# Key projections moved to a bank of the turned scores, values projected last, and the expert loop written out

**Profile.** One profiled execution on the slowest core, in us unless ns is written; L12 is line 12 of the kernel. 1 busy time (PEld: TensorE's weight loads), 2 busy tenths in 40 slices (PEclk: granted clock), 3 DMA queues, 4 the chain that ended last, 5 costly groups with the idle time before them and its releaser, 6 DMA issues. The chain is left out here.

```text
span 2914.5 us, 83626 instructions
## 1 busy us (share of the span) xinstructions
PE 2676.4 (92%) x31036; PEld 2291.7 (79%) x31037; DVE 1690.8 (58%) x4767; ACT 1075.5 (37%) x2855; POOL 1397.2 (48%) x2080
## 2 busy tenths in 40 slices
PE   7998887888866999999999999999957999999998
PEld 7997775577735778877787778777846999999998
DVE  2106886687843777777777777777752333333332
ACT  0115554456523444444444444444411111111111
POOL 4402333144312666666666666666653444444443
PEclk9999999999987999999999999999968999999999
DMA  7880000000000111111111111111116655655553
GB/s 224 257 246 7 0 0 1 2 0 0 1 20 20 45 40 39 53 53 51 44 53 53 49 42 49 45 45 35 42 36 219 195 191 190 194 195 197 192 191 103
DMA packets 152219, 249.02 MB, mean 85 GB/s; under 512 B 47420, under 2 KB 111945, under 8 KB 152003
## 3 DMA queue, kind: packets, MB, share of 16 engines
q1 hardware_dynamic: 90290, 101.62, 12.0%
q10 hardware_dynamic: 35360, 99.89, 10.7%
q0 software_dynamic: 26352, 44.60, 4.4%
HBM read 185.06 MB, written 65.69 MB: 86 GB/s over the span
## 5 line engine op out<-in xcount | busy, mean ns | idle before, releaser
L1355 POOL DMA_INDIRECT out<-m_ob,m_ids x153 | 158.8, 1038 | 353.3 <-DVE m_ob L1497 348.3
L1388 ACT ACTIVATE m_hidT<-m_u 128x384 f32<-128x384 f32 x153 | 75.2, 492 | 485.5 <-PE m_u L1440 485.5
L1485 DVE TENSOR_SCALAR m_hidT<-m_u 128x384 f32<-128x384 f32 x153 | 85.3, 558 | 277.8 <-PE m_u L1440 277.8
L1434 PE MATMUL m_u<-m_xa,m_wi 128*128 128x128 f32 x1836 | 232.2, 277 | 1.6 <-ACT m_xa L1392 1.6
L1434 PEld LDWEIGHTS m_u<-m_xa,m_wi 128*128 128x128 f32 x1836 | 227.2, 193 | 2.2 <-issue 2.2
L813 POOL DMA_INDIRECT expert_table<-f_tid_i,f_slot x192 | 193.7, 1009 | 58.5 <-issue 53.3
L822 POOL TENSOR_SCALAR f_ob<-f_rt 99x192 f32<-99x192 f32 x192 | 155.6, 820 | 90.5 <-DVE f_rt L1238 90.4
L967 PE MATMUL f_quad<-f_wv,f_xT 128*99 128x256 f32 (+1 forms) x768 | 196.7, 391 | 0.0
L538 DVE TENSOR_REDUCE t_top<-t_scores 77x12 f32<-77x924 f32 x128 | 138.9, 1085 | 94.7 <-PE t_scores L420 94.7
L799 POOL TENSOR_TENSOR f_rs<-f_ve,f_minus_half 99x3 f32<-99x3 f32 x64 | 55.3, 864 | 280.3 <-DVE f_ve L1183 280.3
L1454 PE MATMUL m_y<-g_wo_low,m_hidT 128*128 x918 | 175.9, 328 | 10.1 <-DMA m_wo_high<-in_wo 9.4
(11 more groups left out here) (255 smaller groups left out, 7032.3 us busy)
## 6 DMA issues: line engine op xcount, KB each, us to landing
m_wi<-in_wi ACTq DMA_DIRECT2D x153, 576.0 KB
t_patches<-in_patches SPq DMA_DIRECT2D x49, 768.0 KB, 5.4
token_rows<-f_rt SPq DMA_DIRECT2D x64, 150.0 KB
token_rows<-f_rt SPq DMA_DIRECT2D x64, 148.5 KB
image_rows<-t_image ACTq DMA_DIRECT2D x49, 192.0 KB, 5.3
f_image<-image_rows SPq DMA_DIRECT2D x128, 73.5 KB
token_rows<-f_rt SPq DMA_DIRECT2D x64, 116.7 KB
out<-f_ob SPq DMA_DIRECT2D x64, 74.2 KB
```

What stands on the lines that cost most here:

```text
L1355: pool.indirect_dma_start(out=out.rearrange("b t n -> (b t) n"), out_offset=bass.IndirectOffsetOnAxis(ap=idt[:, p:p + 1], axis=0), in_=ob[ ...
L1434: pe.matmul(ps_u[f // HC][:, c * TILE:(c + 1) * TILE], wi[:, w, f * 128:(f + 1) * 128], xa[:], start=(c == 0), stop=False, skip_group_chec ...
```

**Old kernel.**

| what | before |
|---|---|
| median of three runs | 2917.21 us |
| profiled execution, its own time | 2916.36 us |
| span of its trace | 2914.5 us |
| TensorE matmuls busy | 2676.4 us (92%) |
| VectorE busy | 1690.8 us (58%) |
| ScalarE busy | 1075.5 us (37%) |
| GpSimd busy | 1397.2 us (48%) |
| TensorE busy in 292 to 560 us (text layer 1) | 228.25 us, granted clock 0.97 |
| TensorE busy in 640 to 910 us (text layer 2) | 204.06 us, granted clock 0.90 |
| TensorE busy in 2300 to 2900 us (experts) | 600.00 us, granted clock 1.00 |

**Reference program.**

```python
# text, 64 sequences of 77 tokens, 12 heads of 16, two layers
q, k, v = jnp.split(h, 3, axis=-1)               # 64 columns each
Q = split_heads(jax.nn.relu(q @ Wq + bq))
K = split_heads(jax.nn.relu(k @ Wk + bk))
V = split_heads(jax.nn.relu(v @ Wv + bv))
scores = jnp.einsum('bqhd,bkhd->bhqk', Q, K) * scale
attn = jax.nn.softmax(scores, axis=-1)
o = jnp.einsum('bhqk,bkhd->bqhd', attn, V).reshape(B, S, D)
t = batchnorm(h + o, g1, b1)
h = batchnorm(t + (t @ Wf + bf), g2, b2)
# experts, 16 of them
h = jax.nn.relu(jnp.einsum('becd,edf->becf', expert_in, wi))
expert_out = jnp.einsum('becf,efd->becd', h, wo)
```

**Patch.** Keys are projected into the first bank of the turned scores (`ps_pt`) instead of the bank of the outputs. Queries and keys of the next pair are projected first in the even turn, ahead of the scores; the values of the present pair are projected last in the even turn. The second half of the heads is turned first, so that the first bank is written after the key copy. ScalarE's order follows, with the output copy one turn later. TensorE's expert loop is written out for all tiles. The core of the diff:

```diff
             def k_relu(pair, par):
...
-                    a = act.activation(k_sb[:, par, c, :], ps_k[:, 2 * c * TXT:2 * (c + 1) * TXT], ACT.Relu,
+                    a = act.activation(k_sb[:, par, c, :], ps_pt[:, 0, 2 * c * TXT:2 * (c + 1) * TXT], ACT.Relu,
...
             def turn(b, n, pair, k, quad):          # ScalarE
                 if k % 2 == 0 and has(b, 2):
                     k_relu(pair + 1, 1 - k // 2)
+                if k % 2 == 1 and has(b, 0):
+                    v_relu(n - 1, (k + 3) % 4)
+                if has(b, -3):
+                    take_o(n - 3, (k + 1) % 2)
+                if k % 2 == 0 and has(b, 2):
+                    q_relu(pair + 1, 1 - k // 2)
                 if has(b, -1):
                     exp(n - 1, (k + 3) % 4)
-                if k % 2 == 0 and has(b, 2):
-                    q_relu(pair + 1, 1 - k // 2)
-                if k % 2 == 1 and has(b, 1):
-                    v_relu(n + 1, (k + 1) % 4)
-                if has(b, -2):
-                    take_o(n - 2, k % 2)
...
-                    mm = pe.matmul(ps_k[:, t], wqk[SLICE:128, c, :], hqk[SLICE:128, par, :], start=True, stop=True)
+                    mm = pe.matmul(ps_pt[:, 0, t], wqk[SLICE:128, c, :], hqk[SLICE:128, par, :], start=True, stop=True)
...
-            def turn_scores(par):
-                for c in range(3):
-                    for r in range(4):
-                        head = 4 * c + r
-                        mm = pe.transpose(...)
+            def turn_scores(par, keys):
+                for head in (6, 7, 8, 9, 10, 11, 0, 1, 2, 3, 4, 5):
+                    c, r = head // 4, head % 4
+                    if head == 0 and keys is not None:
+                        pe.wait_ge(k_made, keys)
+                    mm = pe.transpose(...)
...
             def turn(b, n, pair, k, quad):          # TensorE
+                if k % 2 == 0 and has(b, 2):
+                    if has(b, -2):
+                        pe.wait_ge(v_made, 2 * pair)
+                        pe.wait_ge(exp_done, n - 1)
+                    else:
+                        pe.wait_ge(q_made, pair + 1)
+                        pe.wait_ge(k_made, pair + 1)
+                    project(pair + 1, 1 - k // 2)
+                    if not has(b, -1):
+                        keep_busy(4)
                 if has(b, 0):
...
                     scores(k)
-                if k % 2 == 0 and has(b, 2):
-                    pe.wait_ge(v_made, 2 * pair + 2)
-                    if has(b, -3):
-                        pe.wait_ge(inverted, n - 2)
-                        pe.wait_ge(o_out, n - 2)
-                    project(pair + 1, 1 - k // 2)
...
-                    turn_scores((k + 1) % 2)
+                    turn_scores((k + 1) % 2, pair + 2 if k % 2 == 0 and has(b, 2) else None)
...
-                    if k % 2 == 0 and has(b, 2):
-                        pe.wait_ge(k_made, pair + 2)
+                    if k % 2 == 0:
+                        pe.wait_ge(v_made, 2 * pair)
                     mix((k + 2) % 4)
-                if k % 2 == 1 and has(b, 1):
-                    pe.wait_ge(q_made, pair + 2)
-                    project_v(1 - k // 2)
+                if k % 2 == 0 and has(b, 0):
+                    pe.wait_ge(q_made, pair + (2 if has(b, 2) else 1))
+                    project_v(k // 2)
...
-            for k in range(18):
-                cycle(k, 0, k)
-            with pe.Fori(1, 8) as j:
-                for k in range(18):
-                    cycle(18 * j + k, j, k)
-            for t in range(144, TILES - 2):
-                cycle(t, 8, t - 144)
+            for t in range(TILES - 2):
+                cycle(t, t // 18, t % 18)
```

More of the change, by code:

```diff
@@ L348, in _ @@
                 k_relu(pair0, 0)
-                v_relu(n0, 0)
                 turns(act, layer, turn)
@@ L412, in keep_busy @@
                 for _ in range(n):
-                    pe.matmul(ps_pt[:, 0, 0:2 * D], ident[:], wf[:].rearrange("p c d -> p (c d)"), start=True, stop=True)
+                    pe.matmul(ps_pt[:, 1, 0:2 * D], ident[:], wf[:].rearrange("p c d -> p (c d)"), start=True, stop=True)
             def scores(k):
@@ L422, in scores @@
                 mm.then_inc(scored, 1)
-            def turn_scores(par):
-                for c in range(3):
-                    for r in range(4):
-                        head = 4 * c + r
-                        mm = pe.transpose(ps_pt[0:TXT, head // 6, (head % 6) * TXT:(head % 6 + 1) * TXT], lowered[0:TXT, par, r, c, :],
-                                          ident[0:TXT, 0:TXT])
+            def turn_scores(par, keys):
[3 more added lines that the diff above has]
+                        pe.wait_ge(k_made, keys)
+                    mm = pe.transpose(ps_pt[0:TXT, head // 6, (head % 6) * TXT:(head % 6 + 1) * TXT], lowered[0:TXT, par, r, c, :],
+                                      ident[0:TXT, 0:TXT])
                 mm.then_inc(turned, 1)
@@ L454, in turn @@
                     scores(k)
-                if k % 2 == 0 and has(b, 2):
-                    pe.wait_ge(v_made, 2 * pair + 2)
-                    if has(b, -3):
-                        pe.wait_ge(inverted, n - 2)
-                        pe.wait_ge(o_out, n - 2)
-                    project(pair + 1, 1 - k // 2)
-                    if not has(b, -1):
-                        keep_busy(4)
                 if has(b, -1):
@@ L484, in _ @@
                 project(layer * PAIRS, 0)
-                pe.wait_ge(q_made, layer * PAIRS + 1)
-                project_v(0)
                 turns(pe, layer, turn)
```

**After the run.** Run time went down by 1.1%.

The changed kernel takes 2884.38 us (median of four runs, 2882.51 to 2885.16) against 2916.77 us for the kernel before on the same chip. The ratio is 0.9889 with a 95% interval of 0.9872 to 0.9906: faster by 32.4 us, inside the range that was given, and 7.4 us slower than the single value of 2877 us.

What follows compares the result with a forecast made beforehand. The prediction took TensorE, running almost without a gap, to bound the text attention: 2917 us, less 43.5 us of waits, plus 4 us for lost staging slack, gives about 2877 us, with a range of 2861 to 2895 us.

Steps and rivals of the forecast that it cites:

- The main cause: Text attention: TensorE runs almost without a gap, and the change removes its waits before the query/key projection, 0.89 and 0.53 us.
- The main term: Text attention, both layers: waits before the projection (35.8 us) and the mix (7.7 us) go, so 43.5 us can come off.
- The estimate of about 7 us for a pair: Text attention, projection to projection: 7.63 us less waits of 0.53 and 0.15 us leaves about 7 us.
- what was taken off the gain: Text attention: staging on GpSimd loses its 1.83 us slack and ends about when the projection wants to start; 4 us lost.
- The loop written out: Experts: writing out the loop changes nothing, as tiles follow each other 4.52 us apart with TensorE never idle.
- The prediction's way to a slower kernel: Experts: TensorE waits for written-out instructions, 0.5 us for each of 126 tiles, 63 us, giving 2940 us; chance of slower 0.06.

**Why the prediction was right, and where its sum missed.**

**The main cause, as predicted.** The change makes the kernel faster, 2884.4 us against 2916.8 us, because TensorE bounds the text attention (busy 182.6 of 185 us in a steady stretch after) and no longer stands still before the projection of queries and keys. Before, that projection wrote the bank from which ScalarE was copying the mixed outputs; in 23 pairs TensorE waited 16.2 us for that copy and 3.5 us for the key copy. After, 2.4 us of waiting remain in the same stretch, and a pair takes 7.09 us instead of 7.87 us.

**It takes both parts of the change.** The prediction counted on the new bank and the new place together, and the runs bear this out. With the new bank alone (and the second half of the heads turned first) the kernel took 2909.1 us: TensorE then waited 0.48 us for the key copy before it could turn the second six heads into the same bank. With the new order alone it took 3065.7 us: the projection then waited 1.8 us a pair for the outputs that had just been mixed, and the clock fell as well. The Trainium skill, PSUM — Partial Sum Buffer, section "PSUM bank collisions raise a hardware error", asks for semaphores by bank and 32-partition quadrant and not by address. The wait of 0.48 us is by bank: the first of the six heads goes to columns that only the first of the three key copies reads, and TensorE waits for the last. No run here shows a collision itself.

**The main term came out right by luck.** It was put at 43.5 us, the idle time before the projection (35.8 us) and before the mix (7.7 us), as the sum over the two layers. But the rows that gave it begin at 300 us, when the first layer had been running since 228 us; they hold 54 of the 64 projections, and over both layers these waits take 49.5 us (40.5 and 9.0 us). Nor does all idle time go: in the 28 steady intervals of each layer the two waits took 48.2 us, and 5.1 us of idle time stay before the projection, for which the profile shows no releaser. The difference of 43.1 us agrees with the 43.6 us by which these intervals became shorter, so the mechanism holds. That 43.5 lies so close is two misses that cancel. The estimate of about 7 us for a pair was met: 7.00 and 7.17 us alternate.

**The step that failed is what was taken off the gain.** The prediction took off 4 us because the staging copies on GpSimd were to end about when the projection wants to start. They do come close, 0.35 to 0.60 us ahead, but nothing waits for them: the idle time that stays lies before the projections with the larger slack, about 0.6 us, and those with the smaller, about 0.3 us, have next to none. So that term is 0; what the 5.1 us wait for is open. Instead 12.2 us were lost where the prediction had not looked (43.6 - 12.2 = 31.4 us, the difference of the two traced executions). The largest part, 7.7 us, is at the start of the two layers: in the new order TensorE has more idle time while the pipeline fills (1.93, 1.58 and 1.07 us at the start of the first layer), and then the granted clock was 0.54 over 15 us, nearly all of it at 1.2 instead of 2.4 GHz. With filler products in those idle times, and nothing else changed, the clock in that stretch was 1.00 and the third interval took 6.98 instead of 12.29 us; the first three intervals of both layers took 40.0 instead of 47.2 us, near the 39.6 us of the kernel before. The kernel then took 2875.8 us, 6.3 us less than the kernel with the same text part and the experts' loop, measured beside it. Of the rest, 3.4 us are at the ends of the layers, where more of the last pairs' work now stands behind the last projection (four turns' scores and two value projections, against three and one; read from the two traces, not tried), and 1.1 us is spread over the rest of the program.

**The loop written out does nothing, as predicted.** Expert tiles follow each other 4.53 us apart in both kernels. With the text part alone and the loop kept, the kernel took 2882.1 us, 0.9882 of the time before, against 0.9889 for the whole change; the experts took 691.1 us with the loop and 690.6 us written out. The prediction's way to a slower kernel, that TensorE would wait for its written-out instructions, did not come: the instruction queue moved 2.88 MB instead of 2.28 MB, and the tiles' spacing shows no sign of it.

**What to carry to other kernels.**

Where the bounding engine waits for a buffer to be copied out, ask which other buffer is free at that time, and then what stands right behind the write: moving only the bank moved the wait to the next reader, and only with other work between write and re-use did it vanish. The idle time that went, counted over exactly the pairs that are compared (43.1 us), gave their gain (43.6 us); check which stretch a row of idle time covers before it is called the sum. Look separately at the few turns in which the pipeline fills and drains, because a new order has other gaps there. And if TensorE's first turns have gaps, look at the granted clock just after them.

**What the runs showed of the hardware.**

A few idle times of 1.1 to 1.9 us, with the engine busy 9.47 of 15 us, were followed by a granted clock of 0.54 over the next 15 us, though TensorE was busy 14.02 us of those. With the start filled, 13.44 of 15 us busy, the clock was 1.00 in the stretch that followed. The Trainium skill, TensorE: Matmul & The Clock Gate, section "A second HAM failure mode: psum-queue depth-cycling", tells of a kernel in which frequent small idle times between groups of matmuls make the clock swing between its two levels; the traces here agree, with the 1.1 to 1.9 us and the 0.54 above. When the order alone was changed, with 1.8 us of waiting in each pair, the clock settled in neither text layer: 0.83 from 280 to 450 us and again from 640 to 810 us.
